# T matmuls of a pair-product kernel on 64 by 64 tiles instead of a block diagonal

**Profiler page.** How to read it: one execution, slowest core, us unless ns; L and a number is a source line. 1 busy time by engine, 2 the same in 40 slices (tenths; PEclk the granted TensorE clock), 3 DMA queues, 4 the chain that set the end, 5 groups by cost and what they waited for, 6 DMA issues and landing times.

```text
span 94.8 us, 3303 instructions; the slowest of 8 cores (90.0 to 94.8 us)
## 1 busy us (share of the span) xinstructions
PE 81.5 (86%) x1259; PEld 68.1 (72%) x1259; DVE 63.6 (67%) x124; ACT 43.0 (45%) x139; POOL 26.3 (28%) x29
## 2 busy tenths in 40 slices
PE   2991878734999899969999999899999999989981
PEld 2330366513989798759789998688898998979960
DVE  4714196999785889948598998958899932700020
ACT  0002904952412965665169258357827716530031
POOL 2057750576044018002600738480000000000000
PEclk9999999998599999999999999999999999999999
DMA  0851000010001615431532524232240000000000
GB/s 3 230 162 27 22 17 12 0 28 17 13 3 29 180 39 185 79 136 30 184 98 80 145 31 111 39 106 36 94 123 9 7 0 0 7 0 0 7 0 0
DMA packets 3042, 5.42 MB, mean 57 GB/s; under 512 B 934, under 2 KB 1472, under 8 KB 3028
## 3 DMA queue, kind: packets, MB, share of 16 engines
q1 hardware_dynamic: 2180, 4.13, 15.7%
q0 software_dynamic: 704, 0.64, 3.3%
q10 hardware_dynamic: 144, 0.46, 1.6%
HBM read 5.22 MB, written 0.00 MB: 55 GB/s over the span
## 4 chain that ended last, share of the span: by engine, by line
PE 60%; DMA 17%; issue 9%; DVE 4%; POOL 3%; ACT 3%; SPq 0%; ACTq 0%; DVEq 0%; POOLq 0%
PE banks L306 31%; PE banks L332 19%; DMA rows<-table,row_sb 10%; DMA w_part<-pairs_a 6%; PE banks L379 5%; POOL rows L253 3%; PE banks L279 2%; DVE products L503 2%; DVE w_sum L493 1%; PE banks L393 1%; ACT t_high L439 1%; PE banks L365 1%; ACT g L448 1%; DVE products L518 1%; DVE t_low L510 1%
## 5 line engine op out<-in xcount | busy, mean ns | idle before, releaser
L306 PE MATMUL banks<-diagonal,products 128*64 128x80 f32 (+1 forms) x832 | 36.7, 243 | 2.2 <-DVE products L503 0.6
L306 PEld LDWEIGHTS banks<-diagonal,products 128*64 128x64 f32 (+1 forms) x832 | 32.2, 139 | 7.8 <-issue 6.9
L253 POOL DMA_INDIRECT rows<-table,row_sb x22 | 25.4, 1154 | 33.6 <-PE banks L306 25.1
L439 ACT ACTIVATE t_high<-banks 128x320 fp32r<-128x320 f32 (+1 forms) x80 | 26.0, 354 | 18.2 <-PE banks L306 16.6
L503 DVE TENSOR_TENSOR products<-cyclic 128x819 f32<-128x819 f32 x31 | 31.0, 1004 | 0.8 <-ACT cyclic L421 0.8
L510 DVE TENSOR_TENSOR t_low<-banks,t_high 128x320 fp32r<-128x320 f32 x48 | 23.0, 487 | 11.3 <-ACT t_high L439 8.7
L332 PE MATMUL banks<-t_high,w_high 128*128 128x320 f32 (+1 forms) x56 | 18.8, 337 | 0.0
L332 PE MATMUL banks<-t_high,w_low 128*128 128x320 f32 (+1 forms) x56 | 17.3, 309 | 0.0
L332 PE MATMUL banks<-t_low,w_high 128*128 128x320 f32 x48 | 14.8, 309 | 0.0
L332 PEld LDWEIGHTS banks<-t_high,w_high 128*128 128x128 f32 (+1 forms) x56 | 10.5, 188 | 1.5 <-issue 0.2
L266 PE MATMUL banks<-ident 128*128 128x512 f32 (+1 forms) x16 | 9.0, 697 | 1.8 <-POOL ident L237 1.8
(11 more groups left out here) (35 smaller groups left out, 29.0 us busy)
## 6 DMA issues: line engine op xcount, KB each, us to landing
w_sb<-w SPq DMA_DIRECT2D x4, 448.0 KB
top_sb<-top SPq DMA_DIRECT2D x4, 256.0 KB
w_part<-pairs_b ACTq DMA_DIRECT2D x1, 448.0 KB, 5.1
w_part<-pairs_a SPq DMA_DIRECT2D x1, 448.0 KB, 6.1
w_sb<-w SPq DMA_DIRECT2D x1, 384.0 KB
rows<-table,row_sb POOLq DMA_INDIRECT x22, 2.5
w_sb<-w SPq DMA_DIRECT2D x1, 320.0 KB
top_dense<-top SPq DMA_DIRECT2D x1, 32.0 KB
```

Of the source, the lines that this page charges most:

```text
L253: pool.indirect_dma_start(rows[0:n, m, DIM * q:DIM * (q + 1)], None, table, bass.IndirectOffsetOnAxis(ap=row_sb[0:n, 2 * m + q:2 * m + q + ...
L306: last = nc.tensor.matmul(t_bank[row:row + count, col:col + STEP_COLS], products[:, step % RING, pair:pair + count], diagonal[:, step, :], ...
L439: last = act.activation(t_high[u % 2][rows_here, c, cols], t_banks[(CHUNKS * u + c) % T_BANKS][rows_here, cols], ACT.Copy)
```

**Starting point.**

| what | value |
|---|---|
| median of 3 runs | 95.99 us (95.91 to 96.24) |
| profiled execution, time | 96.35 us |
| its span on the slowest core | 94.8 us (cores: 90.0 to 94.8) |
| TensorE matmul (PE) busy | 81.5 us, 86% |
| weight loads (PEld) busy | 68.1 us, 72% |
| VectorE (DVE) busy | 63.6 us, 67% |
| ScalarE (ACT) busy | 43.0 us, 45% |
| GpSimd (POOL) busy | 26.3 us, 28% |
| granted TensorE clock, that core | 0.982 of full |

**Task.**

```python
e = jnp.stack([tbl_0[ids[:, 0]], ..., tbl_38[ids[:, 38]]], axis=1)   # (512, 39, 64)
x0 = h = e; outs = []
for W in (L0_rec_W0, L0_rec_W1):              # (39, 39, 128), (39, 128, 128)
    h = jnp.einsum('bid,bjd,ijh->bhd', x0, h, W)
    outs.append(h)
z = jnp.concatenate(outs, axis=1).sum(axis=-1)
h = jnp.concatenate([z, dense_ctx], axis=1)   # dense_ctx (512, 16)
h = jnp.maximum(h @ W_top1 + b_top1, 0.0)     # 512 wide
h = jnp.maximum(h @ W_top2 + b_top2, 0.0)     # 256 wide
y = h @ W_top3
```

**Change tried.** The block diagonal goes. A T matmul takes 64 rows (one sample), 64 columns of products and the 40 columns of that sample, which lie in `cyclic` behind a column of ones; the four combinations of pair half and sample are issued in a row. A unit is two chunks and fills two banks, one for the even and one for the odd samples of the quad. Each bank is copied in one instruction, the last chunk's too. All counts that wait for chunks now wait for units, and TensorE's groups are units 0 and 1, then 2 and 3.

```diff
-CYCLE = FEATURES + SHIFTS
+CYCLE = 1 + FEATURES + SHIFTS
 SLOTS = FEATURES + 1
-STEP_COLS = 2 * SLOTS
 QUAD = 4
 QUADS = STEPS // QUAD
-COLS = QUAD * STEP_COLS
+HALF_COLS = QUAD * SLOTS
+COLS = 2 * HALF_COLS
 CHUNKS = -(-PAIRS // 128)
 WHOLE = CHUNKS - 1
 TAIL = PAIRS - 128 * WHOLE
-TAIL_STEP = 32
 AGAIN = FEATURES - SHIFTS
-TAIL_STEP_ROWS = AGAIN + TAIL
-TAIL_ROWS = TAIL_STEP * (QUAD - 1) + TAIL_STEP_ROWS
+TAIL_ROWS = AGAIN + TAIL
+UNITS = -(-CHUNKS // 2)
 RING = 2 * QUAD
 T_BANKS = 6
-GROUPS = ((0, 3), (3, CHUNKS))
+GROUPS = ((0, 2), (2, UNITS))
 STARTERS = 3
 FIRST_SHIFTS = 10
 FIRST_CHUNKS = FEATURES * FIRST_SHIFTS // 128
 MULTIPLY_AFTER = (0, 1, 3, 4)
-GATHER_AFTER = (None, None, None, None, 7, 10, 17, 24, 31, 35, 38)
-LOAD_AFTER = (14, 17, 21, 24, 28, 31, 35, 38, 42, 45)
+GATHER_AFTER = (None, None, None, None, 4, 5, 9, 13, 17, 20, 21)
+LOAD_AFTER = (8, 10, 12, 14, 16, 18, 20, 22, 24, 26)
...
+def chunks_of(j):
+
+    return range(2 * j, min(2 * j + 2, CHUNKS))
...
-        diagonal = sb("diagonal", [128, STEPS, STEP_COLS])
         products = sb("products", [128, RING, PRODUCTS])
 
 
-        t_high = [sb(f"t_high{n}", [128, CHUNKS, COLS], FR) for n in range(2)]
-        t_low = [sb(f"t_low{n}", [128, WHOLE, COLS], FR) for n in range(2)]
+        t_high = [sb(f"t_high{n}", [128, CHUNKS, 2, HALF_COLS], FR) for n in range(2)]
+        t_low = [sb(f"t_low{n}", [128, WHOLE, 2, HALF_COLS], FR) for n in range(2)]
...
-            one = ap_of(cyclic[:, :], CYCLE * step, [(0, end - first), (1, FEATURES)])
-            two = ap_of(cyclic[:, :], CYCLE * step + first, [(1, end - first), (1, FEATURES)])
+            one = ap_of(cyclic[:, :], CYCLE * step + 1, [(0, end - first), (1, FEATURES)])
+            two = ap_of(cyclic[:, :], CYCLE * step + 1 + first, [(1, end - first), (1, FEATURES)])
             to = products[:, step % RING, FEATURES * first:FEATURES * end]
             return one, two, to.rearrange("p (s f) -> p s f", f=FEATURES)
+
+        def part_of_t(parts, u, j, q, n=128):
+
+            c = chunks_of(j)
+            return parts[u % 2][0:n, c[0]:c[-1] + 1, q, :]
+
+        def bank_of_t(u, j, q, n=128):
+
+            bank_here = t_banks[(2 * (UNITS * u + j) + q) % T_BANKS]
+            return bank_here[0:n, 0:HALF_COLS * len(chunks_of(j))].rearrange("p (c n) -> p c n", n=HALF_COLS)
...
-            def take_t(u, chunks, steps):
+            def take_t(u, units, steps):
 
 
                 for t in steps:
                     step = QUAD * u + t
-                    for c in chunks:
-                        n = CHUNKS * u + c
-                        t_bank = t_banks[n % T_BANKS]
+                    for j in units:
+                        n = 2 * (UNITS * u + j) + 1
                         if t == 0 and n >= T_BANKS:
 
                             pe.wait_ge(low_kept, n - T_BANKS + 1)
-                        if step == 0 and c == 0:
-
-                            pe.wait_ge(first_products_ready, 1)
-                            pe.wait_ge(diagonal_ready, 1)
-                        if c == (FIRST_CHUNKS if step == 0 else 0):
-
-                            pe.wait_ge(products_ready, step + 1)
-                            pe.wait_ge(diagonal_ready, step // TRIO + 1)
-                        col = STEP_COLS * t
-                        if c < WHOLE:
-                            places = [(lo, 128 * c + lo, 64) for lo in (0, 64)]
-                        else:
-                            places = [(TAIL_STEP * t, 128 * c, TAIL_STEP_ROWS)]
-                        for row, pair, count in places:
-                            last = nc.tensor.matmul(t_bank[row:row + count, col:col + STEP_COLS],
-                                                    products[:, step % RING, pair:pair + count],
-                                                    diagonal[:, step, :], start=True, stop=True)
+                        for c in chunks_of(j):
+                            if step == 0 and c == 0:
+
+                                pe.wait_ge(ones_set, 1)
+                                pe.wait_ge(first_products_ready, 1)
+                            if c == (FIRST_CHUNKS if step == 0 else 0):
+
+                                pe.wait_ge(products_ready, step + 1)
+                            col = HALF_COLS * (c % 2) + SLOTS * t
+                            for lo in (0, 64):
+                                count = 64 if c < WHOLE else PRODUCTS - 128 * WHOLE
+                                if c == WHOLE and lo:
+                                    continue
+                                pair = 128 * c + lo
+                                for q in range(2):
+                                    half = slice(64 * q, 64 * q + 64)
+                                    t_bank = t_banks[(n - 1 + q) % T_BANKS]
+                                    last = nc.tensor.matmul(t_bank[lo:lo + count, col:col + SLOTS],
+                                                            products[half, step % RING, pair:pair + count],
+                                                            cyclic[half, CYCLE * step:CYCLE * step + SLOTS],
+                                                            start=True, stop=True)
                         if t == QUAD - 1:
                             last.then_inc(t_done, 1)
...
-                pe.wait_ge(low_kept, CHUNKS * u + c + 1)
+
+                pe.wait_ge(low_kept, 2 * (UNITS * u + c // 2) + 2)
                 n = 128 if c < WHOLE else TAIL_ROWS
                 shares = [(w0_high, t_high), (w0_low, t_high)]
                 if c < WHOLE:
                     shares.append((w0_high, t_low))
                 for part, (w, t) in enumerate(shares):
-                    last = nc.tensor.matmul(g_bank[:, 0:COLS], w[0:n, c, :], t[u % 2][0:n, c, :],
+                    last = nc.tensor.matmul(g_bank[:, 0:COLS], w[0:n, c, :], t[u % 2][0:n, c, :, :],
...
-                act.activation(out[:, steps, 0:FEATURES], x, ACT.Copy)
-                act.activation(out[:, steps, FEATURES:CYCLE], x[:, :, 0:SHIFTS], ACT.Copy).then_inc(cyclic_ready, 1)
-                if m == 0:
-
-                    act.wait_ge(diagonal_set, 1)
-                act.activation(diagonal[0:64, steps, 0:FEATURES], x[0:64], ACT.Copy)
-                act.activation(diagonal[64:128, steps, SLOTS:SLOTS + FEATURES], x[64:128], ACT.Copy).then_inc(diagonal_ready, 1)
-
-            def keep_high(u, c):
-
-                if c == 0 and u >= 2:
+                act.activation(out[:, steps, 1:1 + FEATURES], x, ACT.Copy)
+                act.activation(out[:, steps, 1 + FEATURES:CYCLE], x[:, :, 0:SHIFTS], ACT.Copy).then_inc(cyclic_ready, 1)
+
+            def keep_high(u, j):
+
+                if j == 0 and u >= 2:
 
                     act.wait_ge(g_done, u - 1)
-                if c == WHOLE and u < 2:
-
-                    act.wait_ge(tail_cleared, 1)
-
-                act.wait_ge(t_done, CHUNKS * u + c + 1)
-                for rows_here, cols in parts_of(c):
-                    last = act.activation(t_high[u % 2][rows_here, c, cols],
-                                          t_banks[(CHUNKS * u + c) % T_BANKS][rows_here, cols], ACT.Copy)
-                last.then_inc(high_kept, 1)
+
+                act.wait_ge(t_done, UNITS * u + j + 1)
+                n = 128 if j < UNITS - 1 else TAIL_ROWS
+                for q in range(2):
+                    act.activation(part_of_t(t_high, u, j, q, n), bank_of_t(u, j, q, n), ACT.Copy).then_inc(high_kept, 1)
...
-            nc.vector.memset(diagonal[0:64, :, SLOTS:], 0.0)
-            nc.vector.memset(diagonal[64:128, :, 0:SLOTS], 0.0)
-            nc.vector.memset(diagonal[0:64, :, FEATURES:SLOTS], 1.0)
-            nc.vector.memset(diagonal[64:128, :, SLOTS + FEATURES:], 1.0).then_inc(diagonal_set, 1)
-            for parts in t_high:
-                last = nc.vector.memset(parts[:, WHOLE, :].bitcast(FP), 0.0)
-            last.then_inc(tail_cleared, 1)
+            nc.vector.memset(cyclic[:, :].rearrange("p (s f) -> p s f", f=CYCLE)[:, :, 0:1], 1.0).then_inc(ones_set, 1)
...
-            def keep_low(u, c):
-
-
-                dve.wait_ge(high_kept, CHUNKS * u + c + 1)
-                for rows_here, cols in parts_of(c, TAIL):
-                    last = nc.vector.tensor_tensor((t_low if c < WHOLE else t_high)[u % 2][rows_here, c, cols],
-                                                   t_banks[(CHUNKS * u + c) % T_BANKS][rows_here, cols],
-                                                   t_high[u % 2][rows_here, c, cols], ALU.subtract)
-                last.then_inc(low_kept, 1)
+            def keep_low(u, j, q):
+
+
+                dve.wait_ge(high_kept, 2 * (UNITS * u + j) + q + 1)
+                n = 128 if j < UNITS - 1 else TAIL
+                to = part_of_t(t_low if j < UNITS - 1 else t_high, u, j, q, n)
+                nc.vector.tensor_tensor(to, bank_of_t(u, j, q, n), part_of_t(t_high, u, j, q, n),
```

(114 more changed lines are left out.)

**Outcome.** New time over old: 1.037, so slower.

The changed kernel takes 99.87 us (median of 4 runs, 98.98 to 100.88) against 96.11 us before (95.91 to 96.69). The ratio is 1.037, with a 95% interval of 1.028 to 1.046: slower by about 3.7%, where 89.5 us had been forecast.

A forecast was written before the change was run, and what follows sets the result against it. TensorE set the pace in the second half before the change, VectorE after it. Saving 1.1 us on each of five quads (5.5 us) and about 1 us in the last gave 89.5 us, between 85.5 and 97.

The forecast's parts named there:

- Four tiles overlap, so a T instruction costs 12 to 15 ns and a quad's T falls from 4.0 to about 2.8 us: In each quad's T: with half the columns a tile takes about 50 to 60 ns, saving some 1.2 us a quad.
- VectorE then binds, and a quad falls from 8.2 to 7.1 us: Per quad: VectorE's 6.6 us plus about 0.5 us of waits, saving 1.1 us on each of five quads.
- T has twice the instructions, and G's twenty matmuls stay: In each quad on TensorE: T instructions double to 208 with four tiles in flight; G's matmuls are unchanged.
- The gathers stay a risk: Gathers start a little earlier in the quad, and a shorter quad may wait for one; no size given.
- The strongest way to the slower side: the tiles do not overlap, 112 us: In T: an instruction keeps nearly 31 ns, T takes 6.4 us a quad, 2.4 us more over seven; slower 0.19.

**Why the prediction was wrong.**

The main cause of the slowdown is the number of T instructions. The change doubles them, from 832 to 1664, and TensorE then stops in the middle of its groups with nothing to wait for, 3.6 us per core on average, up to 2.84 us at once, against next to none before; of the parts of the loss estimated below it is the largest. The run that shows the cost left the old kernel as it was, with block diagonal, banks and waits, and only cut each whole T matmul into two on half the columns of the array: it took 100.43 us instead of 96, 5.1% more (interval 4.0 to 6.2%), with up to 5.0 us of such stops on a core, while an undisturbed T group took no longer than before.

What ends the stops is seen in the traces. In the changed kernel 18.8 us of them, of 28.5 us over the eight cores, stand at places of the program that lie multiples of 256 instructions apart, and each ends 1.3 to 1.6 us after a piece of code landed: TensorE uses its code up faster than it is delivered. Another 6.7 us are short stops on cores 4 to 7 that each follow the issue of a gather by 0.2 to 1.4 us; in the old kernel with doubled instructions these are the larger part (13.6 us, against 3.8 us that wait for code). That the doubled instructions bring both kinds is shown; why the second kind follows gathers is not.

The changed kernel's own 3.7% has other parts too. As an estimate from the rows of both kernels, T saves at most 3.8 us in eight quads (0.47 us each); against it stand 3.6 us of stops, 1.5 us for a slower G (0.19 us a quad) and about 2 us of half clock, together 3.3 us of loss where 3.8 us were measured.

Step by step:

- *Four tiles overlap, so a T instruction costs 12 to 15 ns and a quad's T falls from 4.0 to about 2.8 us.* The direction was right, the size was off. An instruction costs 16 to 18 ns (2.08 us for 128, 1.44 us for 80), a quad's T 3.5 us, and 0.5 us a quad is saved instead of 1.2. The step assumed that a tile's time goes down with its columns. With 60 columns in place of 40 in three of four T matmuls the group of 128 took 2.12 us, so columns were not what bound it.
- *VectorE then binds, and a quad falls from 8.2 to 7.1 us.* Wrong. VectorE waited 19.5 us for ScalarE's copies of T. In an undisturbed stretch TensorE is full: T, G and transposes from 61.31 to 68.89 us, 7.6 us for a quad, against 7.7 us before (65.95 to 73.67 us). The 8.2 us were an average that held waits.
- *T has twice the instructions, and G's twenty matmuls stay.* This is the step that failed. The sum gave the doubled instructions no cost beyond their time on the tiles, and they cost 3.6 us of stops a core. Code comes in pieces of 16 KB (17 pieces, 0.28 MB; before 10 pieces, 0.16 MB). The 2.29 us stop falls at the same instruction of the program when nearly all loads of weights near it are left out (1.94 us there, time 99.94 us), so those loads do not explain it. The Trainium skill says in "Runtime: NRT & Kernel Launch", Instruction fetch mechanics, that an engine's code is refilled in blocks of 16 KiB, 256 instructions, and that crossing into the next is mostly hidden. The trace agrees with the size of the block and not, in this kernel, with the hiding: stops at such crossings lasted 0.35 to 2.84 us. G did not stay either: the last chunk's two matmuls have 31 rows where they had 127 and start 0.24 and 0.25 us behind the matmul before instead of 0.15 us, so that G's twenty take 3.32 us instead of 3.14 us.
- *The clock.* It was not considered. The mean granted clock fell from 0.963 to 0.998 over the cores to 0.927 to 0.965, with half clock after idle time of TensorE. With the gaps near 17 and 22 us filled by dummy matmuls, cores 0 to 3 came back to 0.982 to 1.000 and to 93.4 us on average over six runs, from 95.5 us (91.5 us in the kernel before). There the clock was about half of the loss, with the stops still at 3.7 us a core over the chip. Cores 4 to 7 won nothing (97.7 us, from 96.9 us), and the kernel took 101.2 us. The clock's share of the 3.7% stays open.
- *The gathers stay a risk.* They are not the loss: TensorE waited 6.6 us for gathered rows on the slowest core, and 6.5 us before.
- *The strongest way to the slower side: the tiles do not overlap, 112 us.* Slower came true, but not for this reason, since they do overlap.

Not settled is why the stops that follow a gather's issue appear on the four cores of one half of the chip only (cores 4 to 7 in the changed kernel, 0 to 3 in the old one with doubled instructions). With T and G by turns of one unit these stops grew to 4.4 to 5.1 us a core on cores 4 to 7, and that kernel took 114.7 us. Nor is it settled why cores 4 to 7 of the old kernel with doubled instructions lost 4 us with only 0.8 us of stops a core.

**What to carry to other kernels.**

Count TensorE's instructions, not only its columns: splitting matmuls into smaller tiles pays only while code still arrives as fast as it is used up, and here doubling T's instructions alone cost 5.1% although an undisturbed group took no longer. Idle time put down to "issue" in the middle of a group of matmuls, together with a code queue that has grown (10 to 17 pieces here), is the sign to look for. Then ask where the stops stand: at the same instructions on all cores, a multiple of 256 apart, they wait for code; behind the issue of a gather they are of another kind. Before halving a tile's columns, ask whether they set its time at all: 40 and 60 columns took the same. And look at the matmuls that the change was to leave alone: fewer rows in G's last two made them slower.

**What the runs showed of the hardware that was not expected.**

TensorE can be slowed by its own instruction stream: groups that ran at 16 to 18 ns per pair of weight load and matmul, 2.08 us for 256 instructions, stopped with all data there for up to 2.84 us at multiples of 256 instructions, until 1.3 to 1.6 us after a piece of code of 16 KB had landed. With such small tiles TensorE also stopped for 0.2 to 0.8 us within 1.4 us of the start of a gather's issue on GpSimd, on four of the eight cores; with half the T instructions, in the kernel before, it did not.

Two float32 matmuls of 31 rows behind ones of 128 rows started 0.24 and 0.25 us behind the matmul before, where 127 rows took 0.15 us.

Tiles of 64 rows by 128 columns had no stops but took 50 ns an instruction at full clock, and the granted clock was at half for most of the run (mean 0.66 to 0.73 on the eight cores) with TensorE busy 94% of the span on the slowest core. Tiles of 128 rows by 32 columns with about twice as many instructions kept 0.963 to 0.983.
